# Skip rows of the second scan direction in a buffer of their own, gate projection in other banks, and a shifted plan of side work

**Profile.** How to read it: one execution, slowest core, us unless ns; L and a number is a source line. 1 busy time by engine, 2 the same in 40 slices (tenths; PEclk the granted TensorE clock), 3 DMA queues, 4 the chain that set the end, 5 groups by cost and what they waited for, 6 DMA issues and landing times.

```text
span 4496.7 us, 40326 instructions
## 1 busy us (share of the span) xinstructions
PE 3404.1 (76%) x11626; PEld 1727.4 (38%) x11626; DVE 3683.6 (82%) x2793; ACT 2492.4 (55%) x3491; POOL 2574.1 (57%) x1628
## 2 busy tenths in 40 slices
PE   6400688878788787877878787887878778886897
PEld 2100235523364234632356233642346323551472
DVE  5999787899789997899888997899978998889221
ACT  3533456665565655656566645756556555656262
POOL 1889375674656565574756746565655746567000
PEclk9755899988899888988999888998989888997998
DMA  3999596887868887787978878688877879779100
GB/s 92 221 243 243 119 227 155 193 197 184 189 160 203 198 191 173 173 201 177 226 162 194 195 178 193 164 196 195 198 172 171 201 174 221 160 178 208 38 6 14
DMA packets 224022, 785.09 MB, mean 175 GB/s; under 512 B 25292, under 2 KB 40958, under 8 KB 223518
## 3 DMA queue, kind: packets, MB, share of 16 engines
q0 software_dynamic: 117504, 427.87, 49.5%
q1 hardware_dynamic: 106270, 354.32, 24.7%
HBM read 339.60 MB, written 39.85 MB: 84 GB/s over the span
## 4 chain that ended last, share of the span: by engine, by line
PE 45%; DVE 23%; issue 13%; DMA 7%; ACT 7%; POOL 4%; DVEq 0%; ACTq 0%; SPq 0%; POOLq 0%
DVE pBC L1154 13%; PE pW L646 9%; PE pW L565 9%; DMA y<-hb 7%; PE pW L455 7%; PE pW L498 6%; PE pW L475 4%; PE pW L532 3%; POOL hb L1331 3%; ACT pt L948 2%; PE pW L581 2%; PE pW L703 1%; DVE hb L1122 1%; DVE hb L1163 1%; PE pW L544 1%
## 5 line engine op out<-in xcount | busy, mean ns | idle before, releaser
L1154 DVE TENSOR_TENSOR_SCAN pBC<-pBC,hb 128x1024 f32<-128x1024 f32 x768 | 1757.0, 2288 | 132.5 <-ACT pBC L792 74.0
L1345 POOL DMA_DIRECT2D y<-hb x792 | 756.1, 958 | 955.9 <-DVE hb L1163 897.3
L1331 POOL TENSOR_TENSOR hb<-du_f,b_row 128x1024 f32<-128x1024 f32 x384 | 1015.6, 2652 | 71.1 <-DMA y<-hb 51.9
L1331 POOL TENSOR_TENSOR hb<-uc_b,b_row 128x1024 f32<-128x1024 f32 x384 | 993.3, 2588 | 75.1 <-DMA y<-hb 70.0
L1163 DVE TENSOR_TENSOR hb<-pBC,c_row 128x1024 f32<-128x1024 f32 x768 | 940.0, 1224 | 46.5 <-DVE pBC L1154 2.7
L792 ACT ACTIVATE pBC<-delta,vec 128x1024 f32<-128x1024 f32 x384 | 429.8, 1120 | 341.5 <-DVE hb L1163 341.5
L792 ACT ACTIVATE pBC<-xres,vec 128x1024 f32<-128x1024 f32 x384 | 429.8, 1120 | 322.8 <-DVE hb L1163 322.0
L646 PE MATMUL pW<-area,pt 128*128 128x64 f32 x3456 | 448.4, 285 | 138.0 <-ACT pt L948 138.0
L646 PEld LDWEIGHTS pW<-area,pt 128*128 128x128 f32 x3456 | 419.4, 198 | 192.7 <-ACT pt L948 184.4
L1198 DVE TENSOR_REDUCE stat<-pW 128x1 f32<-128x640 f32 (+7 forms) x361 | 258.5, 752 | 264.2 <-PE pW L568 264.2
L475 PE MATMUL pW<-area,xn_area 128*128 128x512 f32 x576 | 289.4, 661 | 96.8 <-DVE xa L1146 53.4
(11 more groups left out here) (166 smaller groups left out, 4796.1 us busy)
## 6 DMA issues: line engine op xcount, KB each, us to landing
y<-hb POOLq DMA_DIRECT2D x792, 512.0 KB, 7.0
b_row<-bc_rows SPq DMA_DIRECT2D x256, 512.0 KB, 6.2
c_row<-bc_rows SPq DMA_DIRECT2D x256, 512.0 KB, 5.3
du_f<-in_x SPq DMA_DIRECT2D x8, 1536.0 KB, 13.1
kept_residual<-in_x SPq DMA_DIRECT2D x8, 1536.0 KB, 13.9
xres<-kept_residual SPq DMA_DIRECT2D x8, 1536.0 KB, 10.8
out_x<-xa SPq DMA_DIRECT2D x8, 1536.0 KB, 6.9
kept_residual<-hb POOLq DMA_DIRECT2D x16, 512.0 KB, 5.3
```

The lines of the kernel that those rows point to most:

```text
L1154: dve.tensor_tensor_scan(flow(d, buf), flow(d, buf), flow(d, hb[slot(r)][:, :]), 0.0, ALU.mult, ALU.add).then_inc(scan_done, 1)
L1331: pool.tensor_tensor(hb[q % NHB][:, :], du[d][:, k, :], b_row[g % 2][:, :], ALU.mult)\
L1345: pool.dma_start(y[:, k, :], hb[q % NHB][:, :], accum_op=ALU.add).then_inc(y_in[k], 16)
```

**Starting point.**

- median of 3 runs: 4495.2 us (4494.16 to 4502.44)
- profiled execution: 4498.51 us, span 4496.7 us
- VectorE (DVE) busy: 3683.6 us, 82%
- TensorE (PE) busy: 3404.1 us, 76%
- GpSimd (POOL) busy: 2574.1 us, 57%
- ScalarE (ACT) busy: 2492.4 us, 55%
- scan, one (L1154): 2288 ns, 768 of them
- product with C, one (L1163): 1224 ns, 768 of them
- granted TensorE clock, mean: 0.862

**Task.**

```python
# layer 0, for each sample: x_norm = rmsnorm over channels, L = 1024 positions
def mamba(x, ...):                       # run forward, and on the flipped sequence
    u, z = split(x @ in_proj_w.T)        # z is the gate
    u = silu(causal_conv4(u) + conv1d_b)
    dt, Bm, Cm = split(u @ x_proj_w.T)
    delta = softplus(dt @ dt_proj_w.T + dt_proj_b)
    # for each of 384 channels and 16 states n, along the sequence:
    h = exp(delta * A[n]) * h + delta * u * Bm[n]
    y = sum_n(h * Cm[n]) + u * D_param   # u * D_param is the skip
    return (y * silu(z)) @ out_proj_w.T
local = sigmoid(depthwise3x3(x_norm) + dw_b) * x_norm
x = x + res_scale * ((mamba + flipped mamba) * scale_mod + local)
# layer 1, on tokens: causal attention with 6 heads, then a GELU MLP with Kronecker weights
t = t + attention(layernorm(t));  t = t + mlp(layernorm(t))
```

**Modification.** The skip rows of the second direction are written to `area1`, which held the convolution's input, and their adds are issued by `sum_skip` beside rows 21 to 23; the ring `hb` holds scan rows alone. The gate projection and the first convolution of a sample rotate through the banks of `pW` from another start, with waits to match, and the last two finishes move from row 3 to row 2. The side work of the second direction and the first norm move a row earlier; `step_silu`, `step_x`, skip and softplus steps come behind the plan of layer 1 in a row. The projections get a table of rows, attention starts at row 33 with one group in each row, and at a sample's start the third gate comes ahead of all three softplus tiles.

```diff
-RS = 24
-STEPS = ([("step_y", 2, 0)] + [("step_z", n, (5, 7, 8)[n]) for n in range(3)]
-         + [("conv", i, (9, 10, 12, 13, 14, 15)[i]) for i in range(6)]
-         + [("step_u", i, (11, 12, 14, 15, 16, 17)[i]) for i in range(6)]
-         + [("step_silu", 0, 18), ("step_x", 0, 20), ("step_bc", 0, 22)] + [("step_skip", k, RS - KT + k) for k in range(KT)]
-         + [(kind, k, 23 + 3 * k + i) for k in range(KT)
-            for kind, i in (("step_in", 0), ("step_abs", 1), ("step_log", 2), ("step_sum", 2), ("step_copy", 2))])
-FINISH = [("finish", t, (0, 0, 1, 1, 3, 3)[t]) for t in range(6)]
-Q0, S0, S1 = 15, 32, 62
+RS = 21
+STEPS = ([("step_y", 2, 0)] + [("step_z", n, (4, 6, 7)[n]) for n in range(3)]
+         + [("conv", i, (8, 9, 11, 12, 13, 14)[i]) for i in range(6)]
+         + [("step_u", i, (10, 11, 13, 14, 15, 16)[i]) for i in range(6)] + [("step_bc", 0, 21)])
+BEHIND = ([("step_silu", 0, 17), ("step_x", 0, 19)] + [("step_skip", k, RS - KT + k) for k in range(KT)]
+          + [(kind, k, 22 + 3 * k + i) for k in range(KT)
+             for kind, i in (("step_in", 0), ("step_abs", 1), ("step_log", 2), ("step_sum", 2), ("step_copy", 2))])
+FINISH = [("finish", t, (0, 0, 1, 1, 2, 2)[t]) for t in range(6)]
+S0, S1 = 33, 62
+PROJ = (15, 16, 17, 18, 19, 21, 22, 22, 23, 24, 24, 25, 26, 26, 27, 28, 29, 30, 31, 31)
...
-    norm(0, 8, 10, 11, 13, 14) + [("proj", t, Q0 + t * (S0 - 1 - Q0) // NPJ) for t in range(NPJ)] + attention()
+    norm(0, 7, 9, 10, 12, 13) + [("proj", t, PROJ[t]) for t in range(NPJ)] + attention()
...
-SLOTS = [[(kind, n) for kind, n, row in STEPS + FINISH + PLAN if row == r] for r in range(ROWS)]
+SLOTS = [[(kind, n) for kind, n, row in STEPS + FINISH + PLAN + BEHIND if row == r] for r in range(ROWS)]
...
+        skip_row = [area1[:, k * L:(k + 1) * L] for k in range(KT)]
...
# in_project: the gate tiles t = 6 to 11
-                    elif t >= 8:
+                    elif t >= 6:
                         pe.wait_ge(delta_ready, at(6, b, 3))
-                    elif t >= 6:
-                        pe.wait_ge(xa_ready, at(6, b - 1, t - 1))
-                    bank = pW[:, t % 4 if t >= 6 else 2 + t % 2, :]
+                        pe.wait_ge(xa_ready, at(6, b - 1, t - 3))
+                    bank = pW[:, (t + 2) % 4 if t >= 6 else 2 + t % 2, :]
...
# causal, first direction: bank (i + 2) % 4 becomes (i + 3) % 4
                         if i == 0:
+                            pe.wait_ge(r_evac, at(2, b - 1, 0))
+                            pe.wait_ge(ip_evac, at(12, b, 6))
+                        elif i < 4:
                             pe.wait_ge(x2_ready, at(2, b - 1, 0))
...
# ln_mean of the first norm
-                            pe.wait_ge(ip_evac, at(12, latest(b), 10))
+                            pe.wait_ge(ip_evac, at(12, latest(b), 12))
...
# skip, second direction
-                    act.wait_ge(y_in[(RS + k - NHB) % KT], at(YIN, b, 16 * ((RS + k - NHB) // KT + 1)))
-                    act.activation(hb[(RS + k) % NHB][:, :], uc[1][:, k, :], ACT.Identity, scale=dcol).then_inc(yd_ready, 1)
+                    act.wait_ge(cv_ready, at(12, b, 12))
+                    act.activation(skip_row[k], uc[1][:, k, :], ACT.Identity, scale=dcol).then_inc(yd_ready, 1)
...
# ScalarE, attention projections
+                    if n == 14 and not alone(b):
+                        for k in range(KT):
+                            act.wait_ge(y_in[k], at(YIN, b, 16 * (RS // KT + 1)))
...
# GpSimd
+            def sum_skip(b, k):
+                pool.wait_ge(yd_ready, at(6, b, 4 + k))
+                pool.wait_ge(y_in[k], at(YIN, b, landed(RS - KT + k)))
+                pool.dma_start(y[:, k, :], skip_row[k], accum_op=ALU.add).then_inc(y_in[k], 16)
...
+                    for r in range(ROWS):
+                        for kind, i in beside(r, layer1, more):
+                            item(kind, i, b, more)
+                        input_row(b, r)
+                        if r >= LAG:
+                            sum_row(b, r - LAG)
+                        if RS <= r < RS + KT:
+                            sum_skip(b, r - RS)
```

More of the change, by code:

```diff
@@ L99 @@
     + [("mlp_in", 0, S1 + 12), ("mlp_cast", 0, S1 + 13), ("mlp_split", 0, S1 + 14)] + mlp(0, S1 + 14) + mlp(1, S1 + 24), key=lambda x: x[2])
-SLOTS = [[(kind, n) for kind, n, row in STEPS + FINISH + PLAN if row == r] for r in range(ROWS)]
+SLOTS = [[(kind, n) for kind, n, row in STEPS + FINISH + PLAN + BEHIND if row == r] for r in range(ROWS)]
 NEXT = ("next_square", "next_mean", "next_rstd", "next_norm", "next_in", "next_up")
 CROWDED = [n for n in range(1, NG + 1) if any({("values", n - 1), ("scores", n)} <= set(row) for row in SLOTS)]
-STEP = tuple({kind for kind, _, _ in STEPS})
+STEP = tuple({kind for kind, _, _ in STEPS + BEHIND})
 ALONE = [(kind, n) for kind, n, _ in PLAN if kind not in NEXT]
@@ L299, in rows, with landed @@
             return [(r, r // DROWS, r % DROWS // KT, r % KT) for r in range(ROWS)]
-        def slot(r):
-            return (r + (KT if r >= RS else 0)) % NHB
+        def landed(r):
+            return 16 * (r // KT + 1 + (r >= RS))
         def flow(d, ap):
@@ L486, in causal @@
                         if i == 0:
+                            pe.wait_ge(r_evac, at(2, b - 1, 0))
+                            pe.wait_ge(ip_evac, at(12, b, 6))
+                        elif i < 4:
                             pe.wait_ge(x2_ready, at(2, b - 1, 0))
-                        if i < 4:
-                            pe.wait_ge(ip_evac, at(12, b, min(5 + i, 6)))
                         else:
@@ L492, in causal @@
                     elif i < 2:
-                        pe.wait_ge(ip_evac, at(12, b, 11 + i))
+                        pe.wait_ge(ip_evac, at(12, b, 9 + i))
                     else:
@@ L497, in causal @@
                         off = (j if d == 0 else 2 * (NTAP - 1) - j) + c * HALF
-                        mm = pe.matmul(pW[:, 2 + i % 2 if d else (i + 2) % 4, :], cd[m][:, 128 * j:128 * j + 128],
+                        mm = pe.matmul(pW[:, 2 + i % 2 if d else (i + 3) % 4, :], cd[m][:, 128 * j:128 * j + 128],
                                        up[:, m, off:off + HALF], start=(j == 0), stop=(j == NTAP - 1))
@@ L802, in silu_u @@
                 act.wait_ge(cv_ready, at(12, b, i + 1))
-                act.activation(uc[0][:, m, c * HALF:(c + 1) * HALF], pW[:, (i + 2) % 4, :], ACT.Silu,
+                act.activation(uc[0][:, m, c * HALF:(c + 1) * HALF], pW[:, (i + 3) % 4, :], ACT.Silu,
                                bias=vec[:, m, V_CB:V_CB + 1]).then_inc(uc_ready, 1)
@@ L823, in copy_z @@
                 act.wait_ge(op_ready, at(6, b, 0))
-                act.copy(zs[:, m, c * HALF:(c + 1) * HALF], pW[:, t % 4, :]).then_inc(ip_evac, 1)
+                act.copy(zs[:, m, c * HALF:(c + 1) * HALF], pW[:, (t + 2) % 4, :]).then_inc(ip_evac, 1)
             def silu_z(b):
@@ L1015, in iteration @@
                     narrow_copies(b, 0)
+                    gates(b, 2, 3)
                     act.preload_act_table_set(LOG_EXP)
-                    for k in range(2):
+                    for k in range(KT):
                         soft_abs(b, 0, k)
@@ L1020, in iteration @@
                         soft_log(b, 0, k)
[L1021 to L1025, removed]
                     decay(b, 0)
@@ L1153, in scan_row @@
                 buf = pBC[r % 2][:, :]
-                dve.tensor_tensor_scan(flow(d, buf), flow(d, buf), flow(d, hb[slot(r)][:, :]), 0.0,
+                dve.tensor_tensor_scan(flow(d, buf), flow(d, buf), flow(d, hb[r % NHB][:, :]), 0.0,
                                        ALU.mult, ALU.add).then_inc(scan_done, 1)
@@ L1162, in output_row @@
                 dve.wait_ge(scan_done, at(ROWS, b, r + 1))
-                dve.tensor_tensor(hb[slot(r)][:, :], pBC[r % 2][:, :], c_row[g % 2][:, :], ALU.mult)\
+                dve.tensor_tensor(hb[r % NHB][:, :], pBC[r % 2][:, :], c_row[g % 2][:, :], ALU.mult)\
                    .then_inc(m2_done, 1)
@@ L1257, in iteration @@
                         gated(b - 1)
+                    local(b, 2)
                     for k in range(KT):
@@ L1260, in iteration @@
                         times_u(b, k)
-                        if k == 0:
-                            local(b, 2)
                     for r, d, n, k in rows():
@@ L1306, in item @@
                     pool.memset(q_pad[0], 0.0).then_inc(pad_e, 1)
-                elif (kind, n) == ("scores", 0):
+                elif (kind, n) == ("scores", 1):
                     pool.wait_ge(pj_ready, at(NPJ, a, NPJ))
@@ L1314, in item, with input_row @@
                         diagonals()
-            def row_of(q):
-                return q if q < RS else q - KT if q >= RS + KT else None
-            def input_row(b, q, r):
+            def input_row(b, r):
                 d, n, k = r // DROWS, r % DROWS // KT, r % KT
@@ L1326, in input_row, with sum_row @@
```

(23 more changed lines are left out.)

**Forecast.** VectorE was taken to bound the kernel. Gains of 7 + 4 + 5.5 + 1 = 17.5 us a sample, cut to 13, gave 91 us over seven samples plus about 4 in the first: 4400 us, range 4355 to 4450.

**Outcome.** The edit saved 3.2% of the run time.

The kernel after takes 4352.07 us (4345.07 to 4355.45, 4 runs) against 4494.68 us before: a ratio of 0.9678, 95% interval 0.9661 to 0.9696.

A forecast was written before the change was run, and what follows sets the result against it.

The forecast's parts named there:

- Early gate projection with thinner projections: First 32 rows: gate projection starts some 7 us earlier, projections thinned out; decay waits fall from about 11 to 4 us.
- Ring of five: GpSimd's row 24: skip rows leave the five-deep ring for their own buffer; the 6.83 us wait falls to about 3.
- Softplus: Front rows: fewer projection evacuations ahead of the logarithms leave 5 of the 10.6 us of softplus waits.
- Pause: Attention: removing its pause gives a row back, but the row moves to the front; counted as 1 us.
- Start of a sample: The start of a sample stays VectorE-bound and gains 0 to 1 us.
- The deduction for busy DMA engines: Shorter front: DMA engines, 84% busy in a stretch, get little air, so 13 of 17.5 us a sample are kept.
- The first sample: First sample: it has only the ring's stall to lose and gains about 4 us.
- The way to a slower kernel: Step-size matmuls behind projections and skip adds in GpSimd's order each delay rows 3 us more than saved: about 4530 us; slower 0.07.
- Length of the front: First 32 rows of the steady sample: about 30 us lost to waits in 157 us.

**Why the prediction was wrong.**

The forecast named the place and the kinds of wait, and gained 95 us where the chip gained 143. The step that failed is a deduction of 4.5 us a sample for busy DMA engines, which the waits do not show; beside it, the gain from an unbroken attention was set too low. **The main cause of the gain is that VectorE's waits in the first 33 rows of each of seven samples fell from 29.9 to 11.7 us (about 1.5 us of this moves to row 33 with attention), and the largest part of that is the new plan of projections and attention: with it alone put back (projections spread evenly over rows 15 to 30, attention from row 32 with a pause) the kernel took 4423.4 us instead of 4352.1, and the wait for ScalarE's decays returned from 2.2 to 10.3 us a sample.** With the skip rows alone put back into the ring it took 4397.9 us, the second part.

Point by point:

- **Early gate projection with thinner projections, 7 us a sample from the decay waits: right size, but the late start I put first was not the main cause.** The decay waits fell by 8.0 us (10.2 to 2.2). The projection did start 9.6 us after a sample's first scan instead of 17.4, and of these 7.8 us the norm behind it gave back 2.5. But with the late start alone put back the decay waits rose only to 4.1 us, and the kernel took 4375.5 us, 23 us more. TensorE ran without a gap in that stretch, so I took its start for what set the end. The wait in row 17, 3.5 us a sample, does fit that, though it stays away (0.7 us or none) when only the even table or only the late start is put back. The one in row 22, 3.6 us, has another cause: the place of one result in two queues. With the even table (20 projections spread over 16 rows) a projection in row 20 stands on TensorE behind the 5.36 us of the x projection, ScalarE waits to evacuate it, and the next decay stands behind that copy. In the kernel before, TensorE's and ScalarE's timelines show it, and VectorE's scan at 1172.29 waits 3.79 us for that decay:

```profile
1163.23 5.36 PE L510 MATMUL pW<-uc_b,xp_w 128*56 128x512 f32 x12
1170.76 0.48 ACT L930 COPY area<-pW 128x384 f32<-128x384 f32 x1 [5.92 <-PE pW L623]
1171.13 1.12 ACT L792 ACTIVATE pBC<-delta,vec 128x1024 f32<-128x1024 f32 x1
```

With the even table and the earlier attention with its pause alone put back, ScalarE waited 4.89 us in the same place and VectorE 5.85 us in row 22; after the change row 22 has next to none of it (0.2 us a sample). The Trainium skill, "Perfetto Trace Analysis", section "Tensor Engine Instruction", says that ScalarE executes strictly in order. The trace agrees: in that run the decay came only behind that copy and the three others queued before it.
- **Ring of five, 6.83 to about 3 us: undersized in effect.** The visible wait on GpSimd fell by 2.3 us (6.9 to 4.6), less than forecast. Still, with the skip rows alone back in the ring the time rose by 46 us, about 6 us in each steady sample and 4 in the first: the wait on GpSimd rose by 3.2 us and the softplus waits by 2.3. Subtracting one kind of wait in two traces gives the wrong price, since another kind stood at the same rows. One reading was off as well: the 8.44 us DMA on the chain ahead of that wait, which I took for a skip row's, is the add of scan row 22, issued at 1176.14 right behind that row's product. The skip rows' part is that, with three turns of the ring taken by them, row 24 has to wait for the buffer of row 22.
- **Softplus, 10.6 to 5 us: the size was right.** The mean fell from 10.0 to 5.0 us, the longer of its two waits from 6.5 to 0.2 us, while a new one of 1.5 us came at the first of the three softplus tiles. The cause I gave, evacuations of projections ahead of a logarithm, is seen again with the old order of work within a row alone put back: one or two such copies stand between exponential and logarithm, the waits were 8.2 us and the kernel took 4375.3 us.
- **Pause, 1 us: undersized.** The row itself does move, as I said. But the pause also breaks the attention's loop, whose next maximum then waits 5.29 us instead of about 0.7. With one pause alone put back the kernel took 4371.0 us, 2.7 us more a steady sample. Over a whole sample VectorE's waits for attention scores fell from 24.5 to 19.7 us.
- **Start of a sample, 0 to 1 us: right.** From row 61 to the next sample's first scan it is 205.0 us before and 204.6 after.
- **The deduction for busy DMA engines, 4.5 us a sample: the step that failed most.** I cut the sum of the parts from 17.5 to 13 us because the DMA engines were 84% busy; 20.8 us were measured. Over a whole steady sample VectorE's waits fell by 18.7 us (58.2 to 39.5) and its busy time by 2.2 us, so the sum before the cut was close. The engines did get fuller: in rows 15 to 32 of the third steady sample their share rose from 0.81 to 0.98, and the adds of scan rows to `y` landed after 8.3 us instead of 7.0 (medians). But of VectorE's waits in the front only those for GpSimd's input hang on these adds, and they are 4.6 us in all, of which the sum had left 3. So about 1.6 of the 4.5 us at most can be put down to busy engines. Without the deduction the sum, 122 us for seven samples, would have given about 4372 us.
- **The first sample, 4 us: wrong.** It took 436.1 us before and 436.3 after. The ring's stall was there, 5.23 us in row 24, and went; but three waits on GpSimd of 1.55, 0.56 and 3.60 us in rows 22 to 26 came in its place.
- **The way to a slower kernel, by skip adds inside GpSimd's row order and step-size matmuls behind the projections:** the skip adds did make new waits of 4.07 and 4.89 us on GpSimd. VectorE waited 2.48 and 0.57 us behind the first and 2.36 us behind the second, less in all than the 6.9 us that the ring had cost. The softplus waits, where late step sizes would show, fell. Two delays of 3 us in seven samples would have made about 4537 us, where I wrote 4530.
- **Length of the front, 157 us:** in the sample I read, rows 0 to 31 last 161.5 us (1074.29 to 1235.78). No term of the sum uses it.

GpSimd's timeline after shows the two new waits, each until an add on the same tile of `y` has landed (the second and the last line):

```profile
1646.93 0.88 POOL L1338 DMA_DIRECT2D y<-hb  x1
1651.89 0.87 POOL L1344 DMA_DIRECT2D y<-area  x1 [4.07 <-DMA y<-hb]
...
1672.48 0.88 POOL L1338 DMA_DIRECT2D y<-hb  x1 [4.89 <-DMA y<-area]
```

What stays open: the plan's 71 us less the pause's 19 were not split further, into the table's free row 20 and the row that attention gave up. The table was not tried alone. That the free row 20 is what counts in it is read from the queues and not shown by a run of its own. The other banks of the first convolution and the new order at a sample's start were not put back alone either.

**What to carry to other kernels.**

When an in-order engine makes what the bounding engine waits for, look at each foreign result that it must evacuate between two of its own: where that result stands in its producer's queue can be worth more than when the producer's block of work starts. Here the loss of the new plan, whose table leaves a row free of projections behind a 5 us matmul group, cost 71 us (the pause in attention that is part of it costs 19 alone), and the loss of an 8 us earlier start 23. Don't price a part by the drop of one kind of wait, and don't cut a gain because a queue looks busy: read whether the engine that bounds the kernel waits for it.

**What the runs showed of the hardware.**

The DMA engines at a share of 1.00 for 76 us still fed the rows: VectorE was busy 63.66 of 76.40 us there, and its waits on GpSimd in that front were 5.4 us. A full share did not stop the rows, though it went with adds to `y` that landed later, 8.3 us after their issue instead of 7.0.

A share can also stand above 1.00, as in the rows below; it adds up the time of packets, and such a figure stood in the kernel before where VectorE had no wait.

An idle stretch cost TensorE more than its length. The 36 matmuls of the gate projection took 15.68 us right behind other work, and 17.51 and 18.73 us behind 7.67 us of idle time. Busy time by stretch shows the granted clock (the columns are the length, the busy time of TensorE, of its weight loads, of VectorE, ScalarE and GpSimd, then clock, DMA share and GB/s), before the change in the idle time and the two halves of the projection,

```profile
1084.10:1091.70 7.60, 0.00 (x0) 0.00 (x0) 7.46 (x6) 1.79 (x2) 5.82 (x4) 0.72 1.00 250
1091.70:1101.00 9.30, 9.29 (x15) 4.02 (x16) 9.23 (x6) 3.02 (x5) 7.59 (x6) 0.68 1.06 249
1101.00:1110.40 9.40, 9.40 (x23) 4.07 (x22) 9.22 (x7) 4.66 (x6) 8.79 (x6) 1.00 1.05 258
```

and after it in the first half:

```profile
1573.00:1580.80 7.80, 7.80 (x20) 3.42 (x19) 7.66 (x7) 1.12 (x1) 5.60 (x3) 1.00 0.98 245
```

Behind the idle time the mean is 0.68, which mixes the two levels of 1.2 and 2.4 GHz; without it the upper level holds.

A change of ScalarE's function table took 1.28 us, and the activation behind it began at once:

```profile
1635.49 1.28 ACT L819 ACT_TABLE_LOAD   x1
1636.78 2.95 ACT L819 ACTIVATE uc_b<-uc_b 128x1024 f32<-128x1024 f32 x3
1639.75 1.28 ACT L889 ACT_TABLE_LOAD   x1
1641.05 1.12 ACT L794 ACTIVATE pBC<-delta,vec 128x1024 f32<-128x1024 f32 x1
```

The Trainium skill, "ScalarE: Activation LUTs", section "What ACT_TABLE_LOAD costs", gives about 1283 ns for the load and about 1380 ns more for a drain. The load agrees; no drain shows in these rows, which are 0.01 to 0.02 us apart, and the rows decide. The 5.56 us from 1635.49 to 1641.05 stand ahead of the decay for which the next scan waits 1.84 us, the one decay wait that is left in that front.
